# Decay sums of a chunked state-space scan: the first 64 tokens of each block in one matmul pass

**Profiler page.** How to read it: one execution, slowest core, us unless ns; L and a number is a source line. 1 busy time by engine, 2 the same in 40 slices (tenths; PEclk the granted TensorE clock), 3 DMA queues, 4 the chain that set the end, 5 groups by cost and what they waited for, 6 DMA issues and landing times.

```text
span 574.6 us, 8293 instructions
## 1 busy us (share of the span) xinstructions
PE 560.4 (98%) x2370; PEld 384.1 (67%) x2370; DVE 384.2 (67%) x937; ACT 304.2 (53%) x619; POOL 326.9 (57%) x402
## 2 busy tenths in 40 slices
PE   6979999999999999999999999999999999999996
PEld 5847766667566776667756677667766667566763
DVE  3998486774867658766677757676486765865543
ACT  3872465824566354752648337482465734475332
POOL 4368926387183852849535693547817386192950
PEclk9999999999999999999999999999999999999999
DMA  7454325442256422554233531543325532156320
GB/s 270 156 199 148 128 74 192 161 143 93 72 184 208 137 76 85 186 179 164 75 123 132 195 129 74 164 158 134 122 74 192 183 127 95 54 183 211 132 90 19
DMA packets 28893, 79.36 MB, mean 138 GB/s; under 512 B 3120, under 2 KB 9648, under 8 KB 28592
## 3 DMA queue, kind: packets, MB, share of 16 engines
q1 hardware_dynamic: 28128, 78.53, 38.8%
q10 hardware_dynamic: 720, 0.30, 0.2%
HBM read 75.67 MB, written 3.15 MB: 137 GB/s over the span
## 4 chain that ended last, share of the span: by engine, by line
PE 84%; ACT 6%; DVE 5%; issue 3%; POOL 1%; POOLq 0%; ACTq 0%; DVEq 0%
PE bank L1226 35%; PE bank L1059 11%; PE bank L1061 11%; PE bank L1060 11%; PE bank L1167 5%; DVE xc L904 3%; PE bank L1151 2%; PE bank L1178 2%; ACT xraw L658 1%; ACT L682 1%; PE bank L1135 1%; PE bank L1143 1%; PE bank L1130 1%; DVE prod L997 1%; ACT bank L718 1%
## 5 line engine op out<-in xcount | busy, mean ns | idle before, releaser
L1226 PE MATMUL bank<-prod,dn 128*128 128x512 f32 x512 | 246.7, 592 | 0.0
L997 DVE TENSOR_TENSOR prod<-bank,cwb 128x512 f32<-128x512 f32 x256 | 172.5, 683 | 88.8 <-ACT bank L718 80.8
L718 ACT ACTIVATE bank<-bank 128x512 f32<-128x512 f32 x264 | 146.7, 580 | 50.1 <-PE bank L1061 48.7
L1059 PE MATMUL bank<-xl,up_hi 128*128 128x512 f32 x264 | 147.4, 558 | 3.7 <-DVE prod L997 3.3
L1226 PEld LDWEIGHTS bank<-prod,dn 128*128 128x128 f32 x512 | 95.6, 189 | 56.1 <-issue 42.9
L1061 PE MATMUL bank<-xh,up_hi 128*128 128x512 f32 x264 | 104.1, 394 | 0.0
L1060 PE MATMUL bank<-xh,up_lo 128*128 128x512 f32 x264 | 103.7, 393 | 0.0
L510 POOL TENSOR_TENSOR spread_hi<-upper,da_hi 128x512 fp32r<-128x512 f32 x32 | 34.7, 1085 | 93.2 <-DVE da_lo L846 93.2
L521 POOL TENSOR_TENSOR mix<-decay,smask 128x512 f32<-128x512 f32 x32 | 42.2, 1318 | 71.0 <-DVE smask L927 70.8
L1059 PEld LDWEIGHTS bank<-xl,up_hi 128*128 128x128 f32 x264 | 49.9, 189 | 31.9 <-issue 16.1
L1060 PEld LDWEIGHTS bank<-xh,up_lo 128*128 128x128 f32 x264 | 50.1, 190 | 22.9 <-issue 20.1
(11 more groups left out here) (147 smaller groups left out, 797.0 us busy)
## 6 DMA issues: line engine op xcount, KB each, us to landing
cwb<-cw_rows SPq DMA_DIRECT2D x127, 512.0 KB, 4.2
x_tok<-x SPq DMA_DIRECT2D x8, 256.0 KB, 2.9
dn<-w_down SPq DMA_DIRECT2D x2, 1024.0 KB, 11.5
x_res<-x_t SPq DMA_DIRECT2D x8, 256.0 KB, 2.6
out<-S SPq DMA_DIRECT2D x8, 256.0 KB, 4.4
landing<-w_up SPq DMA_DIRECT2D x3, 512.0 KB, 8.1
cw_rows<-cws SPq DMA_DIRECT2D x16, 64.0 KB, 2.1
prod<-w_up SPq DMA_DIRECT2D x1, 512.0 KB, 6.2
```

The costliest lines, as they stand in the source:

```text
L718: act.activation(hid[:, :], hid[:, :], ACT.Silu).then_inc(u_read.sem, 1)
L997: dve.tensor_tensor(prod[:, p % DEPTH, :], u_bank(b, p)[:, :], cwb[:, i % BLOCKS, k % 2, :], ALU.mult)\
L1059: pe.matmul(out_, lhs_hi, rhs_lo, start=start, stop=False)
L1226: pe.matmul(bank[Y_BANK][:, :], dn[:, k, :], prod[:, p % DEPTH, :], start=False, stop=(p == NP))\
```

**Old kernel.**

- median of 3 runs: 576.22 us (576.13 to 577.62)
- the profiled execution: 576.34 us
- its span: 574.6 us
- granted TensorE clock, mean: 0.999 of full speed
- TensorE matmul (PE): 560.4 us, 98% of the span
- VectorE (DVE): 384.2 us, 67%
- GpSimd (POOL): 326.9 us, 57%
- ScalarE (ACT): 304.2 us, 53%

**Computes.**

```
dt = clip(softplus(dt_raw + dt_bias), 0.0001, 0.5)
log_dA = A * dt
cum = cumsum(log_dA)
ldm = cum[i] - cum[j]
decay = exp(ldm where i >= j, else -inf)
scores = (C_i . B_j) * SSD_SCALE * decay
y_intra = sum_j scores[i, j] * x_dt[j]
```

**Change tried.** For tokens t below 64 only rows below 64 of the product with `upper` are not zero. The change puts the low part of da for these tokens on rows 64 to 127, where the zeros were: `da_pair` holds the high part on the first 64 rows (rounded as it is written) and the low part of the same tokens on the last 64. The matching masks are `upper_pair` and `later_pair`, each the upper 64 rows of the old mask twice. One pass over 256 columns (4 heads x 64 tokens) with `later_pair` then adds both parts. The other 256 columns take two passes as before, on `spread_lo` and `spread_hi`, which shrink to 64 tokens. The three passes write into the same bank, in runs of 64 columns.

GpSimd makes three products of 256 columns per block in place of two of 512. VectorE makes two more operations on 64 rows and 16 columns per batch, and `da_step` counts them. ScalarE makes four more copies once, in the setup, after the split of the first expert weights, and GpSimd and TensorE wait for them once (`s_halves`).

```
@@ tiles
+        later_pair = sb("later_pair", [P, P], F32R)
+        upper_pair = sb("upper_pair", [P, HALF_P])
-        spread_hi, spread_lo = sb("spread_hi", [P, J, H, P], F32R), sb("spread_lo", [P, J, H, P], F32R)
+        da_pair = sb("da_pair", [P, J, H], F32R)
+        spread_pair = sb("spread_pair", [P, J, H, HALF_P], F32R)
+        spread_hi, spread_lo = sb("spread_hi", [P, J, H, HALF_P], F32R), sb("spread_lo", [P, J, H, HALF_P], F32R)
-        spread_ready = signal("spread_ready", 2 * J)
+        spread_ready = signal("spread_ready", 3 * J)
-        da_step = signal("da_step_done", 3)
+        da_step = signal("da_step_done", 5)
@@ gpsimd, enter
                     da_step.wait(pool, b)
+                    if first(b) and j == 0:
+                        pool.wait_ge(s_halves, 1)
                     filled["between"].wait_previous(pool, b, j)
-                    for part, spread in ((da_hi, spread_hi), (da_lo, spread_lo)):
-                        pool.tensor_tensor(spread[:, j, :, :], upper[:, :].unsqueeze(1).to_broadcast([P, H, P]),
-                                           part[:, j, :].bitcast(F32).unsqueeze(2).to_broadcast([P, H, P]), ALU.mult)\
+                    for part, mask, spread in ((da_pair, upper_pair[:, :], spread_pair), (da_hi, upper[:, HALF_P:], spread_hi),
+                                               (da_lo, upper[:, HALF_P:], spread_lo)):
+                        pool.tensor_tensor(spread[:, j, :, :], mask.unsqueeze(1).to_broadcast([P, H, HALF_P]),
+                                           part[:, j, :].bitcast(F32).unsqueeze(2).to_broadcast([P, H, HALF_P]), ALU.mult)\
                             .then_inc(spread_ready.sem, 1)
@@ scalar, setup
             split_high(0, SPLITS[0][0], SPLITS[0][1])
+            for rows_of in (slice(0, HALF_P), slice(HALF_P, P)):
+                act.activation(later_pair[rows_of, :], upper[0:HALF_P, :], ACT.Copy, scale=-1.0, bias=1.0)
+                last = act.activation(upper_pair[rows_of, :], upper[0:HALF_P, 0:HALF_P], ACT.Copy)
+            last.then_inc(s_halves, 1)
@@ vector, time_steps
                     dve.tensor_tensor(da_lo[:, :, :], da[:, :, :], da_hi[:, :, :].bitcast(F32), ALU.subtract).then_inc(da_step.sem, 1)
+                    dve.tensor_copy(da_pair[0:HALF_P, :, :], da[0:HALF_P, :, :]).then_inc(da_step.sem, 1)
+                    dve.tensor_tensor(da_pair[HALF_P:P, :, :], da[0:HALF_P, :, :], da_hi[0:HALF_P, :, :].bitcast(F32),
+                                      ALU.subtract).then_inc(da_step.sem, 1)
@@ tensor, scan
                     if first(b) and j == 0:
+                        pe.wait_ge(s_halves, 1)
                         pe.wait_ge(s_first_weights, BY_PE)
-                    spread_ready.wait(pe, b, 2 * j + 1)
-                    o = bank_of("between", j)[:, :]
-                    pe.matmul(o, later[:, :], spread_lo[:, j, :, :].rearrange("p h t -> p (h t)"), start=True, stop=False)
-                    pe.matmul(o, later[:, :], spread_hi[:, j, :, :].rearrange("p h t -> p (h t)"), start=False, stop=True)\
+                    spread_ready.wait(pe, b, 3 * j + 2)
+                    o = bank_of("between", j)[:, :].rearrange("p (h t) -> p h t", h=H)
+                    pe.matmul(o[:, :, 0:HALF_P], later_pair[:, :], spread_pair[:, j, :, :], start=True, stop=True)
+                    pe.matmul(o[:, :, HALF_P:], later[:, :], spread_lo[:, j, :, :], start=True, stop=False)
+                    pe.matmul(o[:, :, HALF_P:], later[:, :], spread_hi[:, j, :, :], start=False, stop=True)\
                         .then_inc(filled["between"].sem, 1)
```

More of the change, by code:

```diff
@@ L27 @@
 DEPTH = 7
+HALF_P = P // 2
 BLOCKS = 4
@@ L245, in build @@
         s_setup = sem("setup_made")
+        s_halves = sem("half_masks_made")
         s_pick = sem("pick_matrices_made")
```

**Estimate beforehand.** The prediction took TensorE, busy for nearly the whole span, and its few waits as the bound; 3.4 us from batches 1 to 7 plus 1.5 from batch 0 took 576.34 to 571.4 us, range 570.4 to 575.8 (82%).

**Effect.** Faster: a run takes 1.0% less time than it did.

The changed kernel takes **571.18 us** (median, 571.10 to 571.41) against 576.92 for the kernel before in the same comparison: ratio 0.990, 95% interval 0.988 to 0.992. The profiled execution took 571.41 us with a span of 569.6; against the one of before (576.34, 574.6) that is 4.9 us less time and 5.0 us less span. Two of the four runs of the kernel before took 1.5 us longer than the other two (577.62 and 577.92 against 576.22 and 576.13), which lifts its median; the 5.0 us between the two profiled executions are what the text explains.

A forecast was written before the change was run, and what follows sets the result against it.

The forecast's parts named there:

- TensorE's passes: Per block on TensorE: three 256-column passes at 0.12 us each, 0.36 in place of 0.46, saving 0.10.
- The rival that load and stream add up: At the three passes: unhidden weight loads make each 0.22 us, giving 579.4 us in all; chance 8%.
- The rule of the Trainium skill named there: At TensorE's weight loads: a load runs beside a matmul in flight only when the two use different row groups.
- GpSimd's and VectorE's own costs: GpSimd's products 0.61 us each, VectorE's two new operations 0.17 together; GpSimd's spreads end about 1.0 sooner per batch.
- The chain from the residual over the tap to the decay: Batches 1 to 7: earlier GpSimd residual frees VectorE's tap, so ScalarE's block 0 decay ends 0.38 us sooner.
- The wait of block 3: TensorE in batches 1 to 7: its wait for block 0's decay falls from 0.32 to about 0.15 us.
- From there the gain stays: TensorE behind block 3: passes follow one another to the batch's end, keeping 0.48 us per batch, 3.4 over seven.
- Batch 0: TensorE's 3.1 us wait for VectorE's product ends 1.3 sooner, blocks 2 and 3 save 0.2: together 1.5 us.
- by its phase: Batch 0's first VectorE tap: shorter GpSimd spreads save 0.2 us on it, against 0.43 on the three other operations.
- Setup: ScalarE's four more copies, about 0.2 us each, are mostly covered by waits for TensorE; under 0.1 left, nothing counted.
- The sum: Whole kernel: 3.4 us from batches 1 to 7 plus 1.5 from batch 0, 4.9 off 576.34, giving 571.4 us.

The follow-up runs named there:

- kernels with filler: Changed kernel plus unread GpSimd products of 96 columns, one per block: 578.80 us profiled with them in all batches, 574.60 in batch 0 only.
- four passes: Changed kernel with the 256-column pass on the high part cut into two of 128 columns: 571.77 us median against 571.18.
- GpSimd's part alone: Kernel before with three GpSimd products of 256 columns per block, TensorE keeping its two passes of 512: 572.54 us profiled, ratio 0.992.
- TensorE's part alone: Changed kernel with one more unread GpSimd product of 64 columns per block in batches 1 to 7 only: 575.0 us median.
- filler in batch 0: Changed kernel with one more unread GpSimd product of 96 columns per block in batch 0 alone: 574.12 us.
- residual later: Kernel before with only GpSimd's residual moved from slot 3 to slot 8: 581.43 us median.
- residual far behind: Kernel before with GpSimd's residual moved from slot 3 to 12, and weights of two more blocks sent ahead of the result's store: 574.14 us profiled.
- split later: Changed kernel with two VectorE taps one slot later and, in batch 0, a VectorE weight split at slot 4 instead of 3: 569.86 us median.

**Why the prediction came out, step by step.**

**TensorE's passes: right.** They end 0.118 apart, where 0.12 was taken. The rival that load and stream add up has 0.22 a pass, and so it is out. The rule of the Trainium skill named there is out with it for these passes. Gaps in the PSUM output cost nothing that shows.

**GpSimd's and VectorE's own costs: nearly.** The spreads take 0.61 as taken. The two operations for da_pair delay GpSimd by 0.28, not 0.17. Even so GpSimd ends 1.29 sooner relative to block 0, not 1.0. The step counted one of before's eight products as held back by a tap, but the last one, in the earlier trace rows at 235.71 for 1.49, is a second; in the changed kernel's batch 3 one of twelve is held (1.06 instead of 0.61).

**The chain from the residual over the tap to the decay: right, and shown.** Moving only the residual frees the tap (1.13 to 0.74) and takes the wait away; adding work to GpSimd brings both back. The residual lets go 0.29 ahead of the tap (234.88 and 235.17). Block 3 comes 5.99 us behind block 0 instead of 6.37 on the mean: 0.38, as taken.

**The wait of block 3: mis-sized.** It is 0.28, not 0.15. The step subtracted TensorE's arrival from the start of the record, 243.25 - 243.02 = 0.23 of wait, although the ends had just given 0.32. With 0.32 and its other terms it would have been 0.32 - 0.38 + 3 x 0.10 = 0.24. The saving per batch does not hang on it, since block 3 starts when the decay ends in either case.

**"From there the gain stays": wrong.** Behind block 3 stands a new wait of 0.08 for VectorE's product, which eats most of block 3's own 0.10. It is worth 0.6 us over seven batches, and moving the two taps brought it back. Even so a batch gains 0.46: 0.38 + 0.107 - 0.08 are 0.40. The other 0.06 gathers in steps under 0.02 in the second half of the batch. The kernels with filler and with four passes have 0.06 to 0.07 there too, and those built on the kernel before (GpSimd's part alone, the two with the residual moved) have none, so it comes neither from GpSimd's end nor from array time; its cause is open.

**Batch 0: one part mis-sized.** It gave 1.75 us, where 1.5 was taken. VectorE and TensorE in batch 0, beside the earlier trace rows, then the same place on TensorE before:

```profile
26.41 3.03 DVE L922 SCALAR_TENSOR_TENSOR xc<-xraw,conv_sb,xc 128x512 f32<-128x512 f32 x3
29.37 1.63 DVE L402 TENSOR_TENSOR up_lo<-landing,up_hi 128x1024 fp32r<-128x1024 f32 x1
```

```profile
31.65 0.50 PE L1077 MATMUL bank<-xl,up_hi 128*128 128x512 f32 x1 [1.52 <-DVE prod L1015]
```

```profile
33.20 0.50 PE L1059 MATMUL bank<-xl,up_hi 128*128 128x512 f32 x1 [3.10 <-DVE prod L997]
```

TensorE gets the product 1.55 sooner, not 1.3. The mis-sized term is the first tap: it takes 0.99 instead of 1.59 and so saves 0.60, where 0.2 was taken "by its phase". The next two taps and the split save 0.43 to 0.44 each, as taken. That is 1.90, less 0.32 by which the first tap starts later (26.41 and 26.09). Blocks 2 and 3 then save 0.2, as forecast: from that wait to the end of block 3 TensorE takes 3.60 instead of 3.81. The run of TensorE's part alone has the same batch 0 and ends it at 35.55, so one execution gives this gain to about 0.2. In the changed kernel the wait still ends with VectorE's product; the filler in batch 0 shows that GpSimd's total is close behind.

**Setup: right as far as the runs tell.** The last copy of L635 starts at 14.50 in the changed kernel, at 14.28 in the run of TensorE's part alone, which has the same setup, and at 14.31 before.

**The sum.** 7 x 0.46 + 1.75 = 5.0 against 3.4 + 1.5 = 4.9. That it is so close is luck: the seven batches gave 0.2 less than forecast and batch 0 0.25 more. The share of the two parts is the better lesson. Of the 4.9 us between the profiled executions 3.8 come with GpSimd's part alone, and GpSimd was busy for 57% of the span. Only 1.1 come on top with the rest of the change, in which TensorE's passes were cut by 3.4; four passes lose just 0.1 to 0.6 of that again, and some 0.4 is the open part of seven batches.

**What to carry to other kernels.**

When one engine is busy for the whole span, array time saved ahead of a wait can be lost at that wait, as most of it was here; look for the operation that sets the wait's end, even on an engine that is half idle, and price the change there. An operation that is moved out of one collision must be followed to the place where it lands, as the residual five slots later cost more than it had. After each gain look for the next late operand: here two small moves in the order, found that way, gave another 1.3 us (571.18 to 569.86).

**What the runs showed of the hardware beyond that.**

**A tap beside GpSimd is not always held for the whole of GpSimd's instruction.** Beside the residual, which has two operands, it is held until about 0.2 before the end: it takes 1.13, 1.49 and 1.66 instead of 0.74 and ends 0.55 behind GpSimd's record. But in the earlier trace rows the tap of 239.04 lies wholly within c_pair (238.45 to 240.36, one operand) and takes only 0.98. The Trainium skill (SBUF — State Buffer, SBUF: two separate sides) calls the port pair that VectorE and GpSimd share an exclusive lock: a VectorE operation with two SBUF inputs and a GpSimd one that reads SBUF take it for a whole instruction, the first to start blocking the other; all four cases are of that kind. The first three agree with it but for the last 0.2; for the fourth the measurement decides.

**TensorE's granted clock fell to half at a wait in the middle of a dense stretch, in some executions only.** In the kernel with the residual later, batch 0 is the program of before. TensorE in order of time there, then the table of windows (us, busy of each engine and its count, granted clock, DMA share, GB/s):

```profile
33.15 0.79 PE L1059 MATMUL bank<-xl,up_hi 128*128 128x512 f32 x1 [3.08 <-DVE prod L997]
33.74 0.63 PE L1060 MATMUL bank<-xh,up_lo 128*128 128x512 f32 x1
34.17 0.63 PE L1061 MATMUL bank<-xh,up_hi 128*128 128x512 f32 x1
```

```profile
28.00:34.00 6.00, 2.92 (x10) 1.77 (x9) 5.96 (x7) 4.50 (x8) 6.00 (x5) 0.87 0.78 289
34.00:40.50 6.50, 6.50 (x15) 3.73 (x15) 5.89 (x6) 1.71 (x5) 3.48 (x3) 0.59 0.37 137
40.50:60.00 19.50, 19.21 (x85) 13.01 (x84) 12.94 (x33) 9.02 (x16) 11.16 (x14) 1.00 0.37 130
```

A turn of 512 columns takes 0.43 (ends 34.37, 34.80) in place of 0.23, at 1.2 instead of 2.4 GHz. The means of 0.87 and 0.59 put the fall at about 32.4, while TensorE still stood, and the return to full clock at about 39.3, an estimate from these two rows. Batch 0 ended at 40.38 instead of 37.51. In the profiled execution of before the same wait (3.1 us) was followed by full clock, its row for the same stretch:

```profile
33.20:40.00 6.80, 6.80 (x23) 4.36 (x24) 6.76 (x8) 4.24 (x7) 4.36 (x4) 1.00 0.42 146
```

The filler in batch 0 showed the same at its waits: a mean of 0.66 from 36 to 41 us, which is half for 3.4 us. In the kernel before the spread of single runs goes with the granted clock, of which each run has its mean on record. In its 48 runs beside the experiments spans of 574.5 to 574.9 us have a mean of 0.999 or 1.000, spans of 575.8 to 576.2 have 0.995 to 0.997, and spans of 577.2 to 577.5 have 0.992; the profiled run of the residual later, with the fall above, has 0.992 too. The 575.7 us of the residual far behind have 0.996 or 0.997, its 574.1 have 0.998. The changed kernel, whose wait is half as long, stays within 0.3 us at 0.998 to 1.000. Two runs of other kernels were longer without it (574.16 us at 0.999, GpSimd's part alone; 570.74 at 1.000, split later). That the longer runs of before lost their clock at this same wait fits but was not shown: they have no trace.
